# Rows normalised and ring cleared on ScalarE, root by logarithm and exponential, last four tiles in a hand-written order

## What was changed

In `prepare` the rows are normalised by ScalarE (scale and bias) instead of VectorE, the ring is cleared by ScalarE plane by plane instead of by one GpSimd memset, `edge_turn` comes behind the statistics, and the index lists of the first two tiles are made there. In `main_pass` the reciprocal root is exp(-0.5 ln(var + eps)), from one table of functions that also has the softmax's exponential, loaded once. The four drain periods give way to one order written by hand for each engine; the transposed weights of the last four tiles go through the chunk banks, the last tile's softmax through the gather buffer, and the ring's clears of the last turn are left out.

```diff
             pool.wait_ge(lap_ok, 2 * TPT)
             nc.gpsimd.tensor_scalar(lap[:, 1, :], lap[:, 0, :], most[:, 0:1], float(-P), ALU.add, ALU.add)
             nc.gpsimd.tensor_scalar(lap[:, 2, :], lap[:, 0, :], most[:, 1:2], float(3 * P - LOC + 1), ALU.add, ALU.add).then_inc(lap_ok, 1)
-            nc.gpsimd.memset(acc[:, :, :], 0.0).then_inc(acc_ok, 1)
-            pool.wait_ge(acc_ok, 1)
+            pool.wait_ge(lap_ok, 2 * TPT + 1)
...
             for i in range(TURNS):
-                if i:
-
-                    dve.wait_ge(hn_ok, i)
                 dve.wait_ge(x_in[i % XR], (i // XR + 1) * 16)
                 for k in range(TPT):
                     e = nc.vector.bn_stats(stats[:, k, :], x_t[:, i % XR, k, :])
                 e.then_inc(stats_ok, 1)
-                if i == 1:
-                    own_weights()
-                if i < EDGE_TURNS:
...
                 nc.vector.tensor_scalar(var[:, :], mv[:, :, 1], EPS, None, ALU.add).then_inc(var_ok, 1)
+                if i == 1:
+                    own_weights()
...
                 dve.wait_ge(std_ok, i + 1)
+                if i:
+
+                    dve.wait_ge(hn_ok, i)
                 nc.vector.reciprocal(rstd[:, :], std[:, :]).then_inc(rstd_ok, 1)
                 dve.wait_ge(rstd_ok, i + 1)
-                if i >= 2:
-
-                    dve.wait_ge(table_out[i % 2], (i // 2) * 16)
-                if i == 0:
-                    dve.wait_ge(ones_col, 2)
-                for k in range(TPT):
-                    e = nc.vector.tensor_scalar(hn[:, i % 2, k, 0:D - 1], x_t[:, i % XR, k, 0:D - 1], mv[:, k, 0:1], rstd[:, k:k + 1],
-                                                ALU.subtract, ALU.mult)
-                e.then_inc(hn_ok, 1)
+                nc.vector.scalar_tensor_tensor(out=shift[:, :], in0=mv[:, :, 0], scalar=-1.0, in1=rstd[:, :],
+                                               op0=ALU.mult, op1=ALU.mult).then_inc(shift_ok, 1)
+                if i < EDGE_TURNS:
+                    edge_turn(i)
                 if FOLD_AT <= i <= FOLD_AT + 2 * DH:
                     fold(i - FOLD_AT)
...
                     act.wait_ge(rstd_ok, i)
                 nc.scalar.activation(std[:, :], var[:, :], ACT.Sqrt).then_inc(std_ok, 1)
 
-            convert(0)
-            deviation(0)
+            def centred(i):
+                act.wait_ge(shift_ok, i + 1)
+                if i == 0:
+                    act.wait_ge(ones_col, 2)
+                if i >= 2:
+
+                    act.wait_ge(table_out[i % 2], (i // 2) * 16)
+                for k in range(TPT):
+                    e = nc.scalar.activation(hn[:, i % 2, k, 0:D - 1], x_t[:, i % XR, k, 0:D - 1], ACT.Identity,
+                                             bias=shift[:, k:k + 1], scale=rstd[:, k:k + 1])
+                e.then_inc(hn_ok, 1)
+
+            def clear(a):
+                if a == 0:
+                    act.wait_ge(const_ok, 1)
+                nc.scalar.activation(acc[:, a, 0:RING].rearrange("p (b n) -> p b n", n=P),
+                                     ones[:, :].rearrange("p (b n) -> p b n", b=1).to_broadcast((P, TPT, P)),
+                                     ACT.Copy, scale=0.0).then_inc(acc_ok, 1)
+                if a == PLANES - 1:
+                    nc.scalar.activation(acc[:, :, RING:RING + LOC],
+                                         ones[:, 0:LOC].rearrange("p (b n) -> p b n", b=1).to_broadcast((P, PLANES, LOC)),
+                                         ACT.Copy, scale=0.0).then_inc(acc_ok, 1)
+
             for i in range(TURNS):
-                if i + 1 < EDGE_TURNS:
-                    convert(i + 1)
-                if i + 1 < TURNS:
-                    deviation(i + 1)
+                if i < EDGE_TURNS:
+                    convert(i)
+                deviation(i)
+                centred(i)
                 if i < EDGE_TURNS:
                     columns(i)
+                    if i == 0:
+                        nc.scalar.activation(idx[:, 0:EARLY, :], p_cols[:, 0, 0:EARLY * CPT].rearrange("p (k c) -> p k c", c=CPT),
+                                             ACT.Copy).then_inc(cols_ok, 1)
+                for a in range(i * PLANES // TURNS, (i + 1) * PLANES // TURNS):
+                    clear(a)
+            act.wait_ge(cols_ok, EDGE_TURNS + 1)
+            act.wait_ge(acc_ok, PLANES + 1)
...
     S_HT, S_HTC, S_OWN, S_OWNADD = 10 - CPT, 11 - CPT, 13 - CPT, 14 - CPT
-    S_DEG, S_XS, S_STATS, S_AGGR, S_VAR, S_STD, S_RSTD, S_XN = 14, 15, 16, 17, 18, 19, 21, 22
+    S_DEG, S_XS, S_STATS, S_AGGR, S_STD, S_XN = 14, 15, 16, 17, 18, 22
...
     MSG = (1, 4, 7, 11)
+
+    last_lg = rows[:, 0:2, :].rearrange("p a d -> p (a d)")
+    last_ex = rows[:, 2:4, :].rearrange("p a d -> p (a d)")
+
+    def softmax_in(t, general):
+
+        if not general and isinstance(t, int) and t == TILES - 1:
+            return last_lg, least[:, 1, :], last_ex, tot[:, 1, :]
+        return lg[:, :], least[:, 0, :], ex[:, :], tot[:, 0, :]
+
+    def ends(t, general):
+
+        return not general and isinstance(t, int) and t >= TILES - 4
+
+    def turned(t, general):
+
+        return p_chunk[:, t % BANKS, :] if ends(t, general) else p_lg[:, :]
...
-        if n == S_VAR:
-            dve.wait_ge(mv_ok, t + 1)
-            nc.vector.tensor_scalar(dev[:, 0:1], mv[:, 1:2], EPS, None, ALU.add).then_inc(var_ok, 1)
-        if n == S_RSTD:
-            dve.wait_ge(std_ok, t + 1)
-            nc.vector.reciprocal(dev[:, 2:3], dev[:, 1:2]).then_inc(rstd_ok, 1)
         if n == S_XN:
 
             behind(dve, tok_ps, t if general else t - TPT + 1)
             dve.wait_ge(rstd_ok, t + 1)
-            nc.vector.tensor_scalar(xn[:, k, :], sx[:, k, HG:ROW], mv[:, 0:1], dev[:, 2:3], ALU.subtract, ALU.mult).then_inc(xn_ok, 1)
+            nc.vector.tensor_scalar(xn[:, k, :], sx[:, k, HG:ROW], mv[:, 0:1], dev[:, 1:2], ALU.subtract, ALU.mult).then_inc(xn_ok, 1)
 
 
         if n == S_ADD:
-            behind(dve, ex_ok, t)
+            if ends(t, general) and t == TILES - 1:
+                dve.wait_ge(summed, CHUNKS)
+            else:
+                behind(dve, ex_ok, t)
             dve.wait_ge(lg_ps, t + 1)
-            nc.vector.tensor_tensor(lg[:, :], p_lg[:, :], bfull[:, :], ALU.add).then_inc(lg_ok, 1)
+            nc.vector.tensor_tensor(softmax_in(t, general)[0], p_lg[:, :], bfull[:, :], ALU.add).then_inc(lg_ok, 1)
...
 
     def deviation(act, t):
 
-        act.wait_ge(var_ok, t + 1)
-        behind(act, rstd_ok, t)
-        nc.scalar.activation(dev[:, 1:2], dev[:, 0:1], ACT.Sqrt).then_inc(std_ok, 1)
+        act.wait_ge(mv_ok, t + 1)
+        nc.scalar.activation(dev[:, 0:1], mv[:, 1:2], ACT.Ln, bias=eps[:, 0:1]).then_inc(log_ok, 1)
+        act.wait_ge(log_ok, t + 1)
+        behind(act, xn_ok, t)
+        nc.scalar.activation(dev[:, 1:2], dev[:, 0:1], ACT.Exp, scale=-0.5).then_inc(rstd_ok, 1)
 
...
-    def exponentials(act, t):
+    def exponentials(act, t, general=False):
 
         act.wait_ge(least_ok, t + 1)
-        behind(act, sw_ok, t)
+        if not (ends(t, general) and t == TILES - 1):
+            behind(act, sw_ok, t)
+        from_lg, from_least, to_ex, to_tot = softmax_in(t, general)
         for h in range(H):
-            e = nc.scalar.activation(ex[:, h * G:(h + 1) * G], lg[:, h * G:(h + 1) * G], ACT.Exp, scale=-1.0,
-                                     bias=least[:, h:h + 1], accum_out=tot[:, h:h + 1])
+            e = nc.scalar.activation(to_ex[:, h * G:(h + 1) * G], from_lg[:, h * G:(h + 1) * G], ACT.Exp, scale=-1.0,
+                                     bias=from_least[:, h:h + 1], accum_out=to_tot[:, h:h + 1])
         e.then_inc(ex_ok, 1)
...
         behind(act, sx_out[k], i * 16)
-        nc.scalar.activation(sx[:, k, 0:HG], p_lg[:, :], ACT.Copy).then_inc(swT_ok, 1)
+        nc.scalar.activation(sx[:, k, 0:HG], turned(t, general), ACT.Copy).then_inc(swT_ok, 1)
...
                 if h == 0:
 
                     behind(pe, lg_ok, t)
-                    behind(pe, swT_ok, t if general else t - 1)
+                    if ends(t, general):
+                        pe.wait_ge(swT_ok, min(t - 1, TILES - 4))
+                    else:
+                        behind(pe, swT_ok, t if general else t - 1)
...
         if n == S_SWT:
 
-            if not general:
-                pe.wait_ge(lg_ok, min(t + 2, TILES) if isinstance(t, int) else t + 2)
+            if ends(t, general):
+
+                pe.wait_ge(sw_ok, t + 1)
+                pe.wait_ge(added, CHUNKS)
+                pe.wait_ge(swT_ok, t + 1 - BANKS)
+            elif not general:
+                pe.wait_ge(lg_ok, t + 2)
                 behind(pe, swT_ok, t)
             for j in range(4):
-                e = nc.tensor.transpose(p_lg[:, j * P:(j + 1) * P], sw[:, j * P:(j + 1) * P], ident[:, :])
+                e = nc.tensor.transpose(turned(t, general)[:, j * P:(j + 1) * P], sw[:, j * P:(j + 1) * P], ident[:, :])
             e.then_inc(swT_ps, 1)
 
...
```

(170 more changed lines are left out.)

## The computation

```python
h = layernorm(x)
m = segment_sum((h @ W[type])[src], dst)              # one 256x256 matrix per edge type
x = x + h @ sl_w.T + sl_b + m / max(degree, 1)
n = layernorm(x)
sw = softmax(((n @ W_x + b_x) per head @ W_slice + b_slice) / temp)   # 8 heads x 64 slices
tokens = (sw.T @ (n @ W_fx + b_fx)) / (sum of sw + 1e-5)              # per head, over all nodes
out = x + (sw @ attention(tokens)) @ W_out + b_out
```

## The kernel as it stood

| what | value |
|---|---|
| median of 3 runs | 2537.3 us (2535.35 to 2538.41) |
| profiled execution, its own time | 2539.05 us |
| span of the profile | 2537.2 us |
| TensorE matmul busy | 2268.2 us (89%) |
| GpSimd busy | 1694.1 us (67%) |
| VectorE busy | 1388.5 us (55%) |
| ScalarE busy | 867.2 us (34%) |

### Its profile

One profiled execution on the slowest core, in us unless ns is written; L12 is line 12 of the kernel. 1 busy time (PEld: TensorE's weight loads), 2 busy tenths in 40 slices (PEclk: granted clock), 3 DMA queues, 4 the chain that ended last, 5 costly groups with the idle time before them and its releaser, 6 DMA issues. The chain is left out here.

```text
span 2537.2 us, 50525 instructions
## 1 busy us (share of the span) xinstructions
PE 2268.2 (89%) x13186; PEld 1954.9 (77%) x13186; DVE 1388.5 (55%) x3969; ACT 867.2 (34%) x2389; POOL 1694.1 (67%) x1797
## 2 busy tenths in 40 slices
PE   1268999999999999999999999999999999996999
PEld 0257888887888878788887888888788788884788
DVE  7834555555655556555555656555555555552222
ACT  1001444443433434344444434434344344442000
POOL 2057777777777777777777777777777777750630
PEclk9999999999999999999999999999999999997899
DMA  7833444444444444444444444444444444444982
GB/s 221 273 116 103 136 136 135 135 136 129 138 138 129 136 136 136 138 134 136 137 136 136 136 138 133 136 129 136 136 135 137 136 136 136 135 103 163 341 277 77
DMA packets 169192, 372.26 MB, mean 147 GB/s; under 512 B 38099, under 2 KB 86364, under 8 KB 168862
## 3 DMA queue, kind: packets, MB, share of 16 engines
q0 software_dynamic: 79968, 218.47, 30.3%
q1 hardware_dynamic: 74781, 137.09, 16.3%
q10 hardware_dynamic: 14112, 12.85, 1.5%
HBM read 304.04 MB, written 64.23 MB: 145 GB/s over the span
## 5 line engine op out<-in xcount | busy, mean ns | idle before, releaser
L1062 POOL DMA_INDIRECT a_rows<-table,a_idx x1666 | 1608.1, 965 | 511.9 <-issue 361.6
L1206 PE MATMUL ap_chunk<-a_spot,a_rows 128*128 128x96 f32 x6664 | 930.0, 279 | 136.5 <-DVE acc L1146 68.8
L1206 PEld LDWEIGHTS ap_chunk<-a_spot,a_rows 128*128 128x128 f32 x6664 | 880.4, 195 | 209.7 <-DVE acc L1146 93.0
L1146 DVE TENSOR_TENSOR acc<-acc,ap_chunk 128x192 f32 x1666 | 586.7, 352 | 749.7 <-PE ap_chunk L1206 680.0
L1221 PE MATMUL ap_acc<-w_sb,acc 128*128 128x257 f32 x3136 | 770.7, 388 | 1.1 <-DVE s_sx L674 1.1
L1221 PEld LDWEIGHTS ap_acc<-w_sb,acc 128*128 128x128 f32 x3136 | 574.6, 193 | 70.4 <-issue 1.3
L737 ACT ACTIVATE s_hT<-sp_x 128x256 f32<-128x256 f32 x98 | 37.7, 384 | 715.6 <-PE sp_x L776 715.6
L744 ACT ACTIVATE s_ex<-s_lg,s_least 128x64 f32<-128x64 f32 x784 | 261.3, 334 | 37.4 <-DVE s_least L702 37.4
L1126 DVE TENSOR_TENSOR a_spot<-a_count,keys 128x384 f32<-128x384 f32 (+1 forms) x392 | 226.5, 578 | 1.1 <-issue 1.0
L804 PEld LDWEIGHTS sp_tok<-s_xn,s_sw 128*128 128x128 f32 x784 | 149.3, 191 | 65.7 <-issue 47.0
L732 ACT ACTIVATE s_xT<-sp_x 128x256 f32<-128x256 f32 x98 | 37.7, 384 | 459.3 <-PE sp_x L788 459.3
(11 more groups left out here) (151 smaller groups left out, 1352.7 us busy)
## 6 DMA issues: line engine op xcount, KB each, us to landing
mid<-s_sx SPq DMA_DIRECT2D x98, 384.0 KB, 3.3
o_sl<-mid SPq DMA_DIRECT2D x98, 384.0 KB, 6.4
a_rows<-table,a_idx POOLq DMA_INDIRECT x1666
p_x<-in_x SPq DMA_DIRECT2D x14, 896.0 KB
table<-p_hn SPq DMA_DIRECT2D x14, 896.0 KB, 8.3
s_bs<-in_x SPq DMA_DIRECT2D x98, 128.0 KB, 3.2
s_hrow<-table SPq DMA_DIRECT2D x98, 128.0 KB, 4.5
out<-o_ot ACTq DMA_DIRECT2D x98, 128.0 KB, 3.9
```

What stands on the lines that cost most here:

```text
L1062: pool.indirect_dma_start(out=rows[:, c, :], out_offset=None, in_=table, in_offset=bass.IndirectOffsetOnAxis(ap=idx[:, k, c:c + 1], axis=0 ...
L1146: nc.vector.tensor_tensor(a, a, p_chunk[:, c % BANKS, 0:KW].rearrange("p (a l) -> p a l", l=LOC), ALU.add).then_inc(added, 1)
L1206: e = nc.tensor.matmul(p_chunk[:, c % BANKS, h * KEYS:(h + 1) * KEYS], rows[:, c, h * P:(h + 1) * P], spot[:, c, :], start=True, stop=True)
```

## Forecast, written ahead of the run

GpSimd's gathers were taken to hold the kernel between start-up and tail, so gains come only from the ends: 2,537.3 - 5 (front) - 1 (early lists) - 10 (tail) = 2,521 us, expected range 2,510 to 2,531 us.

## Measured

Faster: a run takes 0.54% less time than it did.

The changed kernel takes 2522.72 us (median of 6 runs, 2521.07 to 2530.01) against 2537.86 us before (6 runs): the ratio is 0.9946, 95% interval 0.9934 to 0.9959. The profiled execution took 2523.99 us, its span is 2521.5 us.

What follows compares the result with a forecast made beforehand.

Steps and rivals of the forecast that it cites:

- GpSimd's gathers hold the middle, so table loads and small operations taken out of it buy nothing: Between start-up and tail: gathers plus idle before them fill 2,120 us; two table loads, two VectorE operations fewer per tile gain nothing.
- The clear on ScalarE frees VectorE of an 8 us stall, worth 5 us: Start of kernel: the 8 us stall goes, but the second edge load must still land, so 5 us gained.
- Front 5 us, plus 1 us for the early lists: Before the first gather: 5 us from the clear on ScalarE, perhaps 1 us from index lists ready earlier.
- Tail 10 us: From the last sums on: 6 us saved up to the last tile's messages, 4 us in the rest of that tile.
- The stretch to the end of the last tile's messages: Tail, first part, 26 us from the last sums: the new order should save 6 us.
- The rest of that tile: Tail, second part, 21 us from the last tile's messages to the last copy: 4 us saved.
- The two terms that were to bring the fall: Tail, second part: ring clear and table load ahead of the root go (2 us); logits' product may fall from 3.75 to 1.9 us.
- The strongest way to slower: ScalarE sets the front's turn: Front: ScalarE's work adds 1.5 us in each of 14 turns; tail, held by in-order wait, returns 8 us: 2,550 us; slower 0.04.

Runs made afterwards that it cites:

- front alone: The kernel before with `prepare` as changed and the first two index lists made there, `main_pass` otherwise as before; 2527.01 us, ratio 0.9966.

## Afterwards

### Why the total was right and its split was not

The forecast was 2,521 us; 2522.7 us were measured. The gain has two causes at the two ends of the kernel, and the larger is the front, where VectorE no longer stalls behind GpSimd's clear and the edge work no longer stands ahead of the root. The front alone took the kernel from 2535.05 to 2527.01 us (ratio 0.9966, 0.9953 to 0.9978; the whole change has 0.9946, 0.9934 to 0.9959), and the first gather came at 138.8 instead of 149.0 us in the trace of the changed kernel. The tail, from the last sums to the token stage, fell from 50.5 to 44.3 us in the traces (2269.66 to 2320.14, and 2261.09 to 2305.41). The intervals of the two ratios overlap a little, so the tail's share rests on the traces. Two terms of the sum were off in opposite directions, the front 4.2 us too small and the tail 3.8 us too large. That they nearly cancelled, and that the total came so close, is luck.

- "GpSimd's gathers hold the middle, so table loads and small operations taken out of it buy nothing": right. With the root alone changed, the time did not fall (ratio 1.0009, 0.9997 to 1.0020), and first to last gather took 2,115.1 us against 2,114.7 us (2263.72 - 149.00). In that one trace the tail was 3.7 us shorter, which the timed runs do not show; why is open.
- "The clear on ScalarE frees VectorE of an 8 us stall, worth 5 us": right in mechanism and size. With the clear alone moved, the first gather came 5.1 us earlier and the ratio was 0.9978 (0.9969 to 0.9988). In the kernel before, the two subtractions ahead of the stalled copy ran at their usual speed beside GpSimd's clear, as its timeline shows:

```profile
10.95 0.42 DVE L341 TENSOR_TENSOR p_place<-p_rows 119x256 f32<-119x256 f32 x1 [2.99 <-ACT p_rows L450]
...
11.30 0.42 DVE L342 TENSOR_TENSOR p_junk<-p_rows 119x256 f32<-119x256 f32 x1
```

  The copy behind them, begun at 11.63 us, lasted 7.99 us, until the clear ended at 19.60; without the clear on GpSimd it takes 0.16 us. The Trainium skill, page "SBUF — State Buffer", section "Who interferes with whom", says that VectorE's copies in a two-port mode and GpSimd exclude each other for a whole instruction, and that operations with two inputs in SBUF collide only with a GpSimd operation that reads SBUF. By that rule a memset stops the copy, if it runs in such a mode, and not the subtractions. The trace agrees; the mode itself no run shows.
- "Front 5 us, plus 1 us for the early lists": too small, 10.2 us in the trace of the changed kernel, 9.3 us in that of the front alone. The step that failed is the term for the front, which left out that the change also puts the edge work behind the statistics. With the clear alone moved the first gather came at 143.9 us; with the clear moved and that order added, rows still on VectorE, at 140.2 us, and the ratio was 0.9965 (0.9950 to 0.9980), near that of the whole front. In each of the seven edge turns VectorE had done the edge work between the row statistics and their last step ahead of the root, so the root waited for it. In the last of these turns the order brings the root from 74.1 to 70.2 us, which is what the first gather then gains: 2.4 us because the root follows the edges' conversion after 1.0 us instead of 3.4, 1.5 us because the conversion is earlier too. What is left for rows on ScalarE and early lists together is 0.5 us (first gather at 139.7 with the front alone) to 1.4 us (138.8 in the changed kernel); these two traces have the same front, so the scatter is as large as what is left, and the 1 us for the lists was not shown.
- "Tail 10 us": 6.2 us in the traces, in other places than forecast. The stretch to the end of the last tile's messages shrank by 8.0 us (6 forecast). The rest of that tile grew by 4.0 us where a fall of 4 us was forecast; this is the step that failed worst. The two terms that were to bring the fall did go the right way: the root no longer waits for a ring clear and a table load, and the logits' product took 2.29 us instead of 3.75. The granted clock over that product was 0.50 of full speed before, the level of 1.2 GHz, after TensorE had stood idle 5.1 us shortly ahead of it; it was 0.82 in the mean after the change.

  What outweighed them is an in-order wait that the sum left out. VectorE stood 7.47 us ahead of the second of the four tiles' softmax weights, until the first one's token product was done, and the last tile's degree, ready at 2278.9, began at 2283.8. With that one group moved behind the last tile's steps, this stretch fell from 24.8 to 21.2 us. The prediction had named an in-order wait, but as the way to slower and not in the sum.

  The sum also left out that the new order moves work from the first stretch into the second. The prediction put the matmuls ordered ahead of the last messages at 19.5 us; TensorE was busy 23.4 of 25.8 us in that stretch before and all 17.8 us after, and in the second 10.9 of 20.8 us before and 15.3 of 24.8 us after. So only 2.4 of the 8.0 us are idle time. Of the other 5.6 us, 4.5 us turn up behind the messages, among them the token products of the first two of the last four tiles (1.9 us each before). This is read from the busy times and was not tried by itself.

  Nor is all of the 6.2 us the order's. With the root alone changed, and the old drain periods, the tail of one trace took 46.8 us instead of 50.5, though the timed runs of that kernel show no gain. How the tail divides between root and order is open.
- What was not in the sum: the handover to the token stage fell from 3.9 to 1.7 us. The trace suggests why: before, the last slices' store was issued at 2315.1, near the copy of the sums, and had still to land; after, at 2301.6, 2 us ahead of it. This was not tried by itself.
- "The strongest way to slower: ScalarE sets the front's turn": not so on the whole. It does seven rows in 3.54 us where 2.8 us were estimated, and the front is as fast with rows on ScalarE (139.7 us to the first gather) as on VectorE (140.2 us). In the edge turns it does come late: the second conversion, now ordered behind the first turn's columns and clears, began at 21.7 us, and at 18.4 us, as soon as its load was there, with rows on VectorE; the root of the last edge turn came at 71.5 instead of 70.2 us. The turns behind it made that good.

### What to carry to other kernels

When several edits meet in one stretch, price the order of work on an in-order engine as a term of its own: here the edge work moved behind the statistics was worth 3.7 us, and the work taken off the same engine 0.5 to 1.4 us, no more than the scatter. In a hand-written tail, check for each engine whether an operation that waits for another tile stands ahead of the chain that ends last; one such wait of 7.5 us cost 3.6 us. A right total says little about its terms, so cut both traces at the same landmarks before explaining it, and compare the busy time in each stretch: of the 8.0 us that one lost here, 5.6 us were work, most of it moved to the next.

### What the runs showed of the hardware

An engine that is busy 28.3 us of 30 held the stretch little: with rows on VectorE the first gather came at 140.2 us, and with rows taken off it (20.5 us busy of the same 30, from 90 to 120 us) at 139.7 us.

One row of 255 columns with scale and bias from a column each takes ScalarE 585 ns, VectorE 405 ns (medians of 98 in the changed kernel and the one before). The Trainium skill, page "ScalarE: Activation LUTs", section "What ACT_TABLE_LOAD costs", gives about 280 ns plus 0.833 ns a column with a column as bias, and 93 ns more for a column as scale. An estimate by these figures is 585 ns for 255 columns, as measured.
